# Step sizes of a selective scan kept in rings of chunks, with two double banks for B, one bank for the step projection and one feed per unit

## The chip, the cores and the metric

One Trainium2 chip, all 8 cores, one launch. Each core computes half the rows of one of four samples; no core talks to another. The metric is the device time of the slowest core in microseconds (us), as the median of several runs. The kernel is a chain of stages with a barrier between them; the change touches one stage, the selective scan (function `scans`).

## The reference, cut to what matters

The last layer of the network runs a selective scan over a map of 192 channels in four directions `k` (rows forward, columns forward, rows backward, columns backward). For each direction and channel, with four states:

```python
def step(h, inp):
    dt_t, u_t, B_t, C_t = inp
    dA = jnp.exp(dt_t[..., None] * A)
    h = dA * h + dt_t[..., None] * B_t[:, :, None, :] * u_t[..., None]
    ...
```

`dt` is the softplus of a projection from rank 12 plus a bias, `u` the channel's input, `B` and `C` come from another projection, and the output is the sum over states of `C` times `h`, plus a skip term, summed over the four directions.

## The kernel before, in words

**Tiles.** A core holds the whole 56x56 map (N = 3136 positions) of its sample, 128 partitions at a time, and needs the scan's output only for its own 28 rows. There are two channel tiles `u`: tile 0 has 128 channels, tile 1 the last 64 channels twice (states 0 and 1 in the lower half, 2 and 3 in the upper). The map is cut into chunks of CH = 448 positions (8 rows or 8 columns); RCH = 4 chunks cover the rows that a core outputs. A *section* is one pair (u, k); `SECTIONS` (L3511) orders them (0,0), (0,2), (0,1), (0,3), (1,2), (1,1), (1,3), (1,0). A section has 7 chunks, or 4 where k = 0. A *unit* `j` is a chunk and two states: 2 units for each chunk of tile 0, 1 for tile 1, 75 units in all. Sections with odd k run by columns. The units of row sections beyond the output rows (6 in section (0,2), 3 in (1,2)) are scanned but not read.

**The work of a unit**, in the order in which data flow:

- PE `spread_b` (L3629): two rows of B, each broadcast over the partitions by a matmul into a PSUM bank; three banks `pB` in turn, so that a bank is free when the scan two steps of the ring earlier is done. `spread_c` (L3635) does the same for C into `pC`.
- ScalarE `decay` (L3714): two exponentials of `dt` times A into `da`, issued two units ahead.
- VectorE `feed` (L3784): two multiplications, one for each bank, of the step input `dtu` into `pB` in place. `scan` (L3794): two scans of 448 elements each (L3810). `read` (L3812): one multiplication of both states with C (L3820 by columns, half the elements; L3822 by rows).
- PE `add` (L3641): sums the two products and, at the last unit of a chunk, the skip term (L3656) or the sum so far (L3663) into `pY`; ScalarE `evacuate` (L3726) copies it out.

**The step sizes.** For each chunk PE `step` (L3599) projects `dtt` into one of two banks `pD`; ScalarE `parts` (L3691) takes relu (L3702) and abs (L3703) of it, `softened` (L3705) exp and ln of the abs (L3710, L3712); GpSimd adds the two to `dt` (L3854) and multiplies it with the input to `dtu` (L3864). For tile 1, from its second section on, VectorE takes the relu (`relu`, L3824, L3832) in place of ScalarE. `dt` and `dtu` are whole maps, two of each, for two sections in turn: while a section is scanned, the next section's step sizes are made, one chunk for each unit in tile 0 and two in tile 1, beginning with the section (`making`, L3561). For column sections the writes go through a turned view (`turned`, L3549), with a stride of 56 elements. A section's decays wait until all of its chunks are made.

**Order.** Nothing reorders: each engine runs its program in the order written. PE: all 4 steps of the first section, then `spread_b(0)`; then, for each unit j, `spread_b(j+1)`, `spread_c(j)`, `add(j-1)`, and the steps due. VectorE: `scan(j)`, `feed(j+1)`, `read(j)`, the relus due. ScalarE: `decay(j+2)`, `evacuate(j-2)`, the step sizes due (and, in the first section, L3689, a turned copy of B and C). SP only loads and stores.

Of the kernel before, what the change touches and what calls it, by code (L numbers as in the profile page):

```python
# [18 lines left out]
N = H * W  # L19
G = 96  # L20
NCH = 7
# [3424 lines left out]
def scans(nc, xc, dts, bcs, dt_wT, vec, sel, ident, ys):  # L3446
# [4 lines left out]
    with ExitStack() as ctx:  # L3451
# [18 lines left out]
        dt = [sb(f"s_dt{i}", [128, N]) for i in range(2)]  # L3470
        dtu = [sb(f"s_dtu{i}", [128, N]) for i in range(2)]
# [5 lines left out]
        pB = [pt(f"s_pb{i}") for i in range(3)]  # L3477
        pC = pt("s_pc", 2)
        pY = pt("s_py")
        pD = [pt(f"s_pd{i}") for i in range(2)]  # L3480
# [40 lines left out]
        made = [sum(CHUNKS[:s]) for s in range(NS + 1)]  # L3521
# [21 lines left out]
        def span(c, n=CH):  # L3543
            return slice(c * CH, c * CH + n)
# [16 lines left out]
        def making(r, lag, s):  # L3561

            if s + 1 == NS:
                return range(0)
            size = start[s + 1] - start[s]
            per = 1 if size == 2 * NCH else 2
            return range(max(0, per * (r - lag)), min(CHUNKS[s + 1], per * (r - lag + 1)))

# [25 lines left out]
        def _(pe):  # L3594
# [4 lines left out]
            def step(s, c):  # L3599
                u, k = SECTIONS[s]  # L3600
                n = made[s] + c
                if n >= 2:
                    pe.wait_ge(step_evac, n - 1)
                if n - 2 >= made[KD + 1]:
                    pe.wait_ge(relu_done, n - 1 - made[KD + 1])
                pe.matmul(pD[n % 2][:, 0, 0:CH], wd[:, k, 128 * u:128 * u + 128], dtt[:, span(c)], start=True, stop=True).then_inc(step_done, 1)  # L3606
# [22 lines left out]
            def spread_b(j):  # L3629
                for e in range(2):  # L3630
                    if 2 * j + e >= 3:
                        pe.wait_ge(scanned, 2 * j + e - 2)
                    spread(j, e, pB[(2 * j + e) % 3][:, 0, :], 0).then_inc(b_spread, 1)
# [32 lines left out]
            for c in range(CHUNKS[0]):  # L3666
                step(0, c)
            spread_b(0)
            for j in range(NJ):
                s = units[j][0]  # L3670
                if j + 1 < NJ:
                    spread_b(j + 1)
                if is_read[j]:
                    spread_c(j)
                if j and is_read[j - 1]:
                    add(j - 1)
                for c in making(j - start[s], 0, s):
                    step(s + 1, c)
# [3 lines left out]
        def _(a):  # L3682
# [8 lines left out]
            def parts(s, c):  # L3691

                u, k = SECTIONS[s]
                n = made[s] + c
                if s >= 2:
                    a.wait_ge(dtu_ready, made[s - 1])
                    a.wait_ge(decay_ready, start[s - 1])
                    a.wait_ge(b_used, 2 * start[s - 1])
                a.wait_ge(step_done, n + 1)
                put = lambda t: turned(t[:, :])[:, 8 * c:8 * c + 8, :] if k % 2 else img(t[:, span(c)])  # L3700
                if s <= KD:
                    a.activation(put(dt[s % 2]), img(pD[n % 2][:, 0, 0:CH]), ACT.Relu, bias=db[:, u, k:k + 1])  # L3702
                a.activation(put(dtu[s % 2]), img(pD[n % 2][:, 0, 0:CH]), ACT.Abs, bias=db[:, u, k:k + 1]).then_inc(step_evac, 1)  # L3703

            def softened(s, c):  # L3705
                k = SECTIONS[s][1]
                e = turned(dtu[s % 2][:, :])[:, 8 * c:8 * c + 8, :] if k % 2 else dtu[s % 2][:, span(c)]
                n = made[s] + c + 1
                a.wait_ge(step_evac, n)
                a.activation(e, e, ACT.Exp, scale=-1.0).then_inc(exp_taken, 1)  # L3710
                a.wait_ge(exp_taken, n)
                a.activation(e, e, ACT.Ln, bias=1.0).then_inc(log_taken, 1)  # L3712

            def decay(j):  # L3714
                s, c, pr = units[j]
                u, k = SECTIONS[s]
                if j >= 4:
                    a.wait_ge(scanned, 2 * (j - 3))
                a.wait_ge(dt_ready, c + 1 if s == 0 else made[s + 1])
                n = scan_size(s, c)  # L3720
                for e in range(2):
                    at = NST * k + 2 * pr + e if u == 0 else KD * NST + 2 * k + e
                    last = a.activation(da[j % 4][:, e, 0:n], dt[s % 2][:, span(c, n)], ACT.Exp, scale=al[:, at:at + 1])  # L3723
                last.then_inc(decay_ready, 1)
# [19 lines left out]
            for c in range(CHUNKS[0]):  # L3744
                parts(0, c)
                softened(0, c)
                if c == 1:
                    a.wait_ge(a_ready, 2)
                    decay(0)
                    decay(1)  # L3750
            for j in range(NJ):
                s = units[j][0]
                r = j - start[s]
                wide = start[s + 1] - start[s] == 2 * NCH
                if j + 2 < NJ:
                    decay(j + 2)
                if j >= 2 and last_of[j - 2]:
                    evacuate(j - 2)
                if wide:
                    for c in making(r, 2, s):  # L3760
                        softened(s + 1, c)
                for c in making(r, 1, s):
                    parts(s + 1, c)
                if not wide:
                    for c in making(r, 1, s):
                        softened(s + 1, c)
                if s == 0 and r >= 1:
                    column(r - 1)
# [4 lines left out]
        def _(v):  # L3773
# [10 lines left out]
            def feed(j):  # L3784
                s, c, pr = units[j]
                n = scan_size(s, c)
                if pr == 0:
                    v.wait_ge(dtu_ready, made[s] + steps[s].index(c) + 1)
                for e in range(2):
                    b = pB[(2 * j + e) % 3][:, 0, 0:n]  # L3790
                    v.wait_ge(b_spread, 2 * j + e + 1)
                    v.tensor_tensor(b, dtu[s % 2][:, span(c, n)], b, ALU.mult).then_inc(b_used, 1)  # L3792

            def scan(j):  # L3794
# [5 lines left out]
                v.wait_ge(decay_ready, j + 1)  # L3800
                if j >= 4 and reads[j - 3]:
                    v.wait_ge(c_used, reads[j - 3])
                if before_at >= 0:
                    v.wait_ge(scanned, 2 * (before_at + 1))
                for e in range(2):
                    state = 0.0
                    if before_at >= start[s]:
                        state = h[before_at % 4][:, e, 0:1] if back else h[before_at % 4][:, e, CH - 1:CH]
                    v.wait_ge(b_used, 2 * j + e + 1)
                    v.tensor_tensor_scan(along(h[j % 4][:, e, 0:n]), along(da[j % 4][:, e, 0:n]), along(pB[(2 * j + e) % 3][:, 0, 0:n]), state, ALU.mult, ALU.add).then_inc(scanned, 1)  # L3810
# [13 lines left out]
            def relu(s, c):  # L3824

                k = SECTIONS[s][1]
                n = made[s] + c
                v.wait_ge(dtu_ready, made[s - 1])
                v.wait_ge(decay_ready, start[s - 1])
                v.wait_ge(step_evac, n + 1)  # L3830
                put = turned(dt[s % 2][:, :])[:, 8 * c:8 * c + 8, :] if k % 2 else img(dt[s % 2][:, span(c)])
                v.tensor_scalar(put, img(pD[n % 2][:, 0, 0:CH]), db[:, 1, k:k + 1], 0.0, ALU.add, ALU.max).then_inc(relu_done, 1)  # L3832

            feed(0)
            for j in range(NJ):
# [5 lines left out]
                s = units[j][0]  # L3841
                if s >= KD:
                    for c in making(j - start[s], 1, s):
                        relu(s + 1, c)

        @block.gpsimd
        def _(p):
            def step_size(s, c):
                k = SECTIONS[s][1]
                put = lambda t: turned(t[:, :])[:, 8 * c:8 * c + 8, :] if k % 2 else t[:, span(c)]  # L3850
                p.wait_ge(log_taken, made[s] + c + 1)
                if s > KD:
                    p.wait_ge(relu_done, made[s] + c + 1 - made[KD + 1])
                p.tensor_tensor(put(dt[s % 2]), put(dt[s % 2]), put(dtu[s % 2]), ALU.add).then_inc(dt_ready, 1)  # L3854

            def step_input(s, c):
                u, k = SECTIONS[s]
                p.wait_ge(dt_ready, c + 1 if s == 0 else made[s + 1])
# [5 lines left out]
                p.tensor_tensor(img(dtu[s % 2][:, span(c)]), img(dt[s % 2][:, span(c)]), x, ALU.mult).then_inc(dtu_ready, 1)  # L3864

            for c in steps[0]:
                step_size(0, c)
                step_input(0, c)
            for s in range(1, NS):
                for c in range(CHUNKS[s]):  # L3870
                    step_size(s, c)
                for c in steps[s]:
                    step_input(s, c)
# [332 lines left out]
```

## Time and profile before

| | us |
|---|---|
| median of 3 runs (lowest to highest) | 2266.66 (2265.76 to 2271.48) |
| the profiled execution, its own time | 2270.64 |
| its span on the slowest core, core 4 | 2268.8 |
| the spans of the other cores | 2249.7 to 2267.5 |
| TensorE busy in the span | 1781.8 (79%) |
| VectorE busy | 1533.4 (68%) |
| ScalarE busy | 1010.8 (45%) |
| GpSimd busy | 572.8 (25%) |

The span is the time from the first to the last instruction of a core; the execution's own time has some 2 us around it. The scan stage takes the stretch from 1861 to 2217 us of the span. Matmuls overlap, so a busy TensorE is not an engine at its peak; the granted clock is the share of 2.4 GHz that the TensorE got, and 0.50 is its lower level, 1.2 GHz.

### The profile page before, as it was taken

The page shows a single profiled execution, that of the slowest core. Times are in us where ns is not written, and L with a number is a line of the kernel's source. Part 1 is how long each engine was busy: PE and PEld are TensorE (multiplying, and loading weights), DVE is VectorE, ACT ScalarE, POOL GpSimd, SP SyncE. Part 2 cuts the span into 40 slices and gives each one's busy share as a digit, 9 for nine tenths or more (in the row PEclk, how much of TensorE's full clock was granted, in tenths as well). Part 3 has the DMA queues.
Part 4 walks back from the last instruction along what each step waited for, and adds up shares of the span by engine and source line. Part 5 has one row for each costly group of instructions (what it writes and reads, how often), then busy time and mean ns, then how long its engine had stood idle before and what let it go on. Part 6 is the DMA issues. An engine that isn't in the chain of part 4 may idle for free. (4 is left out here: it accounts for less than half of the span.)

```text
span 2268.8 us, 33990 instructions; the slowest of 8 cores (2249.7 to 2268.8 us)
## 1 busy us (share of the span) xinstructions
PE 1781.8 (79%) x13703; PEld 1107.7 (49%) x13703; DVE 1533.4 (68%) x2007; ACT 1010.8 (45%) x1629; POOL 572.8 (25%) x405
## 2 busy tenths in 40 slices
PE   1943699999999985999687775868887968777885
PEld 0522677777777764666443553433333323344231
DVE  5418888887887844776433795734885647888883
ACT  1312266666666652222111353225530538776852
POOL 3006334444444400000032220330001004332530
PEclk9976899999999987999888897889998987777668
DMA  9994121122212004220034442220002132000003
GB/s 276 164 158 72 18 57 26 26 44 57 33 26 43 8 12 125 93 86 21 17 125 146 130 152 67 105 73 0 0 12 85 40 110 53 1 1 15 1 1 98
DMA packets 134253, 146.15 MB, mean 64 GB/s; under 512 B 77264, under 2 KB 127020, under 8 KB 133328
## 3 DMA queue, kind: packets, MB, share of 16 engines
q1 hardware_dynamic: 116784, 112.10, 19.0%
q0 software_dynamic: 6144, 20.03, 3.2%
q10 hardware_dynamic: 11168, 11.84, 2.9%
q8 instruction: 109, 1.79, 0.3%
q14 instruction: 48, 0.39, 0.1%
HBM read 89.19 MB, written 54.73 MB: 63 GB/s over the span
## 5 line engine op out<-in xcount | busy, mean ns | idle before, releaser
L94 PE MATMUL b_pc<-b_cuth,b_wdm 128*98 128x392 f32 x1248 | 411.0, 368 | 90.0 <-POOL b_wdm L619 59.5
L624 POOL TENSOR_TENSOR b_cutl<-b_cut,b_cuth 128x868 fp32r<-128x868 f32 x72 | 253.6, 3543 | 335.7 <-ACT b_cuth L793 335.7
L94 PEld LDWEIGHTS b_pc<-b_cuth,b_wdm 128*98 128x98 f32 x1248 | 210.8, 169 | 119.8 <-POOL b_wdm L619 72.7
L94 PE MATMUL b_pc<-b_cutl,b_wdm 128*98 128x392 f32 x624 | 218.5, 350 | 0.0
L842 ACT ACTIVATE b_band<-b_psel 124x392 f32<-124x392 f32 x320 | 141.6, 497 | 70.2 <-PE b_psel L735 65.5
L3854 POOL TENSOR_TENSOR s_dt<-s_dt,s_dtu 128x448 f32<-128x448 f32 x50 | 75.5, 1515 | 309.9 <-ACT s_dtu L3712 296.4
L3810 DVE TENSOR_TENSOR_SCAN s_h<-s_da,s_h,s_pb 128x448 f32<-128x448 f32 (+1 forms) x126 | 134.1, 1105 | 0.0
L3792 DVE TENSOR_TENSOR s_pb<-s_dtu,s_pb 128x448 f32<-128x448 f32 (+1 forms) x150 | 84.3, 607 | 57.9 <-PE s_pb L3626 57.7
L820 ACT ACTIVATE b_at<-b_pbt 128x448 bf16<-128x448 bf16 x168 | 82.2, 546 | 78.8 <-PE b_pbt L715 78.8
L735 PE MATMUL b_psel<-b_at,b_sel 128*124 128x196 bf16 x704 | 99.6, 255 | 20.1 <-ACT b_band L842 13.8
L94 PEld LDWEIGHTS b_pc<-b_cutl,b_wdm 128*98 128x98 f32 x624 | 106.5, 171 | 5.5
L752 PE MATMUL b_po<-b_band,b_vt 124*32 124x112 f32 x2688 | 100.9, 277 | 1.3 <-DVE b_band L1118 1.3
L1494 ACT ACTIVATE c_hid<-c_ph,c_vec 128x448 f32<-128x448 f32 x84 | 50.1, 633 | 109.1 <-PE c_ph L94 109.1
L735 PEld LDWEIGHTS b_psel<-b_at,b_sel 128*124 128x124 bf16 x704 | 74.2, 135 | 47.1 <-ACT b_band L842 30.3
L2989 DVE SCALAR_TENSOR_TENSOR j_zc<-j_zt,kept_vec,j_zc 128x896 f32<-128x896 f32 x88 | 91.0, 1101 | 8.1 <-ACT j_zt L2930 8.1
L3606 PE MATMUL s_pd<-s_dtt,s_wd 48*128 48x448 f32 x100 | 74.0, 859 | 27.3 <-DMA s_wd<-in_dt_wT 14.6
L3723 ACT ACTIVATE s_da<-s_dt,s_vec 128x448 f32<-128x448 f32 (+1 forms) x150 | 88.7, 646 | 8.6 <-DVE s_h L3810 4.6
L793 ACT ACTIVATE b_cuth<-b_cut 128x868 fp32r<-128x868 f32 x72 | 63.8, 938 | 64.2 <-DVE b_cut L969 44.4
L752 PEld LDWEIGHTS b_po<-b_band,b_vt 124*32 124x32 f32 x2688 | 78.0, 112 | 24.8 <-issue 23.0
L94 PE MATMUL c_ph<-c_xah,c_w 128*128 128x448 f32 (+1 forms) x336 | 82.5, 390 | 4.0 <-DVE c_xal L1505 4.0
L3651 PE MATMUL s_py<-s_prod,s_idf 128*128 128x224 f32 (+1 forms) x176 | 68.4, 525 | 12.9 <-ACT s_ycol L3742 9.2
L2508 PE MATMUL e_pc<-e_at,e_diag 128*128 128x448 f32 x144 | 56.3, 554 | 23.8 <-ACT e_at L2536 23.8
(687 smaller groups left out, 4321.5 us busy)
## 6 DMA issues: line engine op xcount, KB each, us to landing
b_qk<-mid_qkvp SPq DMA_DIRECT2D x48, 240.2 KB
a_seen<-in_x_all SPq DMA_DIRECT2D x6, 1568.0 KB, 13.1
d_vt<-mid_vd SPq DMA_DIRECT2D x60, 96.0 KB
mid_qkvp<-a_out SPq DMA_DIRECT2D x21, 248.0 KB, 20.0
mid_qkvp<-a_out ACTq DMA_DIRECT2D x21, 248.0 KB, 19.1
a_x<-in_x SPq DMA_DIRECT2D x7, 672.0 KB, 15.5
c_ain<-mid_att SPq DMA_DIRECT2D x7, 672.0 KB
c_xin<-in_x SPq DMA_DIRECT2D x7, 672.0 KB
```

What stands on the lines that cost most here:

```text
L94: mm = pe.matmul(dst, rounded(w[a]), rounded(x[b]), start=start and i == 0, stop=stop and i == 2)
L624: p.tensor_tensor(rounded(cut_lo[n % 2][:, c0:c1]), cut[n % 2][:, c0:c1], cut_hi[n % 2][:, c0:c1], ALU.subtract).then_inc(inputs_cut, 1)
L735: mm = pe.matmul(selection(h, x)[0:124, sl, (c - c0) * 196:(c - c0) * 196 + 196], selt[:, sl, c, :], at[:, dp, c, 28 * hf:28 * hf + 28, :] ...
L752: mm = pe.matmul(pO[32 * g:32 * g + 32, 112 * s:112 * s + 112], vt[:, 14 * hf + 4 * s + g + d, 32 * (h % 4):32 * (h % 4) + 32], band[:, d, ...
L820: last = a.activation(at[:, dp, :, 8 * q:8 * q + 8, :], pbt[:, 448 * dp:448 * dp + 448].rearrange("p (n c i) -> p c n i", c=CL, i=NI), ACT ...
L842: a.activation(band[:, 2 * dp + sl, c0:c0 + 2, :, :, :, :].rearrange("p c t r a i -> p (c t r a i)"), selection(h, x)[0:124, sl, 0:392], A ...
L2989: v.scalar_tensor_tensor(dst, src, gw[:, t, k:k + 1], dst, ALU.mult, ALU.add).then_inc(tap_done, 1)
L3606: pe.matmul(pD[n % 2][:, 0, 0:CH], wd[:, k, 128 * u:128 * u + 128], dtt[:, span(c)], start=True, stop=True).then_inc(step_done, 1)
L3723: last = a.activation(da[j % 4][:, e, 0:n], dt[s % 2][:, span(c, n)], ACT.Exp, scale=al[:, at:at + 1])
L3792: v.tensor_tensor(b, dtu[s % 2][:, span(c, n)], b, ALU.mult).then_inc(b_used, 1)
L3810: v.tensor_tensor_scan(along(h[j % 4][:, e, 0:n]), along(da[j % 4][:, e, 0:n]), along(pB[(2 * j + e) % 3][:, 0, 0:n]), state, ALU.mult, AL ...
L3854: p.tensor_tensor(put(dt[s % 2]), put(dt[s % 2]), put(dtu[s % 2]), ALU.add).then_inc(dt_ready, 1)
```

## The change

`dt` and `dtu` become rings of 6 chunks, made one chunk at a time, each due a fixed number of units (LEAD = 4) before its first unit. Every chunk is stored in scan order: for column sections the step projection reads `dtt` through the turned view, and ScalarE, VectorE and GpSimd read and write without a stride (GpSimd still reads the input turned). `pD` is one bank. `pB` is two tiles of two banks, one for each of two units in turn, and `feed` is one multiplication of 896 elements with `dtu` broadcast over the two states. VectorE takes the relu from the first chunk of tile 1 on (25 chunks; before 18). The first section's steps are no longer made all at once.

```diff
-        dt = [sb(f"s_dt{i}", [128, N]) for i in range(2)]
-        dtu = [sb(f"s_dtu{i}", [128, N]) for i in range(2)]
+        RING, LEAD = 6, 4
+        dt = [sb(f"s_dt{i}", [128, CH]) for i in range(RING)]
+        dtu = [sb(f"s_dtu{i}", [128, CH]) for i in range(RING)]
...
-        pB = [pt(f"s_pb{i}") for i in range(3)]
+        pB = [pt(f"s_pb{i}", 2) for i in range(2)]
...
-        pD = [pt(f"s_pd{i}") for i in range(2)]
+        pD = pt("s_pd")
...
+        chunks = [(s, c) for s in range(NS) for c in steps[s]]
+        chunk_of = [chunks.index((s, c)) for s, c, _ in units]
+        first_unit = [chunk_of.index(g) for g in range(len(chunks))]
+        end_unit = first_unit[1:] + [NJ]
+        starting = {j: g for g, j in enumerate(first_unit)}
+        VECTOR_FROM = sum(CHUNKS[:KD])
...
             # PE
+            def step(g):
+                s, c = chunks[g]
                 u, k = SECTIONS[s]
+                if g:
+                    pe.wait_ge(step_evac, g)
+                if g - 1 >= VECTOR_FROM:
+                    pe.wait_ge(relu_done, g - VECTOR_FROM)
+                src = turned(dtt[:, :])[:, 8 * c:8 * c + 8, :] if k % 2 else img(dtt[:, span(c)])
+                pe.matmul(img(pD[:, 0, 0:CH]), wd[:, k, 128 * u:128 * u + 128], src, start=True, stop=True).then_inc(step_done, 1)
...
             def spread_b(j):
-                for e in range(2):
-                    if 2 * j + e >= 3:
-                        pe.wait_ge(scanned, 2 * j + e - 2)
-                    spread(j, e, pB[(2 * j + e) % 3][:, 0, :], 0).then_inc(b_spread, 1)
+                if j >= 2:
+                    pe.wait_ge(scanned, 2 * (j - 1))
+                spread(j, 0, pB[j % 2][:, 0, :], 0)
+                spread(j, 1, pB[j % 2][:, 1, :], 0).then_inc(b_spread, 1)
...
-            for c in range(CHUNKS[0]):
-                step(0, c)
+            step(0)
             spread_b(0)
+            for j in range(1, LEAD + 1):
+                if j in starting:
+                    step(starting[j])
...
-                for c in making(j - start[s], 0, s):
-                    step(s + 1, c)
+                if j + LEAD + 1 in starting:
+                    step(starting[j + LEAD + 1])
...
             # ScalarE
+            def parts(g):
+                s, c = chunks[g]
                 u, k = SECTIONS[s]
+                if g >= RING:
+                    a.wait_ge(dtu_ready, g - RING + 1)
+                    a.wait_ge(decay_ready, end_unit[g - RING])
+                    a.wait_ge(b_used, end_unit[g - RING])
+                a.wait_ge(step_done, g + 1)
+                if g < VECTOR_FROM:
+                    a.activation(dt[g % RING][:, :], pD[:, 0, 0:CH], ACT.Relu, bias=db[:, u, k:k + 1])
+                a.activation(dtu[g % RING][:, :], pD[:, 0, 0:CH], ACT.Abs, bias=db[:, u, k:k + 1]).then_inc(step_evac, 1)
...
+                if j + LEAD in starting:
+                    parts(starting[j + LEAD])
+                    softened(starting[j + LEAD])
...
             # VectorE
             def feed(j):
-                if pr == 0:
-                    v.wait_ge(dtu_ready, made[s] + steps[s].index(c) + 1)
-                for e in range(2):
-                    b = pB[(2 * j + e) % 3][:, 0, 0:n]
-                    v.wait_ge(b_spread, 2 * j + e + 1)
-                    v.tensor_tensor(b, dtu[s % 2][:, span(c, n)], b, ALU.mult).then_inc(b_used, 1)
+                g = chunk_of[j]
+                v.wait_ge(dtu_ready, g + 1)
+                b = pB[j % 2][:, :, 0:n]
+                v.wait_ge(b_spread, j + 1)
+                v.tensor_tensor(b, dtu[g % RING][:, 0:n].rearrange("p (o n) -> p o n", o=1).broadcast_to([128, 2, n]), b, ALU.mult).then_inc(b_used, 1)
...
+                if starting.get(j + LEAD, 0) >= VECTOR_FROM:
+                    relu(starting[j + LEAD])
...
             # GpSimd
+            for g in range(len(chunks)):
+                step_size(g)
+                step_input(g)
```

## Rows read from the trace of the kernel before

**Rows 1.** The page, its first line.

```profile
span 2268.8 us, 33990 instructions; the slowest of 8 cores (2249.7 to 2268.8 us)
```

**Rows 2.** Who waited for whom, VectorE, 1866 to 2217 us.

```profile
DVE s_pb L3792 <- PE s_pb L3626: 57.7, 26, 14.1
```

**Rows 3.** Stretches by section, (1,2) in two: us; busy PE, PEld, DVE, ACT, POOL; clock.

```profile
1879.40:1917.21 37.81, 32.05 (x76) 13.10 (x75) 29.15 (x40) 33.69 (x61) 21.34 (x20) 0.75 0.10 24
1917.21:1974.15 56.94, 40.42 (x102) 16.54 (x101) 50.84 (x65) 45.97 (x64) 21.93 (x14) 0.73 0.00 1
1974.15:2030.67 56.52, 41.95 (x143) 23.21 (x142) 51.82 (x71) 44.23 (x63) 21.95 (x14) 0.82 0.00 1
2030.67:2086.72 56.05, 43.21 (x142) 24.75 (x141) 51.69 (x71) 33.91 (x63) 15.64 (x14) 0.72 0.00 0
2086.72:2108.85 22.13, 17.33 (x38) 7.02 (x39) 16.65 (x23) 15.66 (x20) 6.43 (x4) 0.50 0.09 37
2108.85:2127.88 19.03, 12.67 (x42) 4.17 (x40) 14.67 (x18) 12.95 (x18) 13.31 (x10) 0.61 0.00 1
2127.88:2167.33 39.45, 33.71 (x114) 12.31 (x112) 32.61 (x43) 32.05 (x44) 19.77 (x13) 0.67 0.00 0
2167.33:2200.84 33.51, 31.46 (x115) 14.02 (x112) 28.29 (x40) 18.18 (x35) 13.24 (x12) 0.58 0.00 1
```

**Rows 4.** Timeline of VectorE: start, us, line, tiles, count.

```profile
1902.36 1.13 DVE L3792 TENSOR_TENSOR s_pb<-s_dtu,s_pb 128x448 f32<-128x448 f32 x2
1903.40 1.08 DVE L3822 TENSOR_TENSOR s_prod<-s_h,s_pc 128x896 f32<-128x896 f32 x1
1904.40 2.17 DVE L3810 TENSOR_TENSOR_SCAN s_h<-s_da,s_h,s_pb 128x448 f32<-128x448 f32 x2
...
1920.78 1.14 DVE L3792 TENSOR_TENSOR s_pb<-s_dtu,s_pb 128x448 f32<-128x448 f32 x2
1921.82 2.06 DVE L3810 TENSOR_TENSOR_SCAN s_h<-s_da,s_pb 128x448 f32<-128x448 f32 x2
```

**Rows 5.** Tiles s_pd, s_dt and s_bcc: ns shortest/median/longest, first and last start.

```profile
L3703 ACT ACTIVATE s_dtu<-s_pd,s_vec x50: 617/1046/1107, 1872.6 to 2184.4; 128x448 f32<-128x448 f32 x50
L3832 DVE TENSOR_SCALAR s_dt<-s_pd,s_vec x18: 674/1024/1050, 2097.5 to 2187.1; 128x448 f32<-128x448 f32 x18
L3854 POOL TENSOR_TENSOR s_dt<-s_dt,s_dtu x50: 1125/1810/1827, 1874.6 to 2188.5; 128x448 f32<-128x448 f32 x50
L3689 ACT ACTIVATE s_bcc<-s_bct x7: 1002/1026/1041, 1889.9 to 1917.4; 96x448 bf16<-96x448 bf16 x7
```

**Rows 6.** Timeline of PE in section (1,3), clock 0.50.

```profile
2170.32 0.96 PE L3626 MATMUL s_pb<-s_bcc,s_sel 96*64 96x448 bf16 x4
2171.06 0.59 PE L3626 MATMUL s_pc<-s_bcc,s_sel 96*64 96x224 bf16 x4
2171.44 1.70 PE L3651 MATMUL s_py<-s_prod,s_fold 128*64 128x224 f32 x4
2173.07 1.01 PE L3663 MATMUL s_py<-s_ycol,s_idf 64*64 64x224 f32 x2
2174.00 3.35 PE L3606 MATMUL s_pd<-s_dtt,s_wd 48*128 48x448 f32 x4
2177.28 0.96 PE L3626 MATMUL s_pb<-s_bcc,s_sel 96*64 96x448 bf16 x4
```

**Rows 7.** Timeline of PE, row units at the low clock, and two steps at the high one.

```profile
2122.61 3.25 PE L3651 MATMUL s_py<-s_prod,s_fold 128*64 128x448 f32 x4 [2.92 <-ACT s_ycol L3742]
2125.79 1.68 PE L3656 MATMUL s_py<-s_xt,s_skip 64*64 64x448 f32 x2
...
2134.81 1.77 PE L3606 MATMUL s_pd<-s_dtt,s_wd 48*128 48x448 f32 x4
```

**Rows 8.** Timeline of the stage's start, all engines.

```profile
1878.73 1.30 PE L3626 MATMUL s_pb<-s_bct,s_sel 96*128 96x448 bf16 x3 [1.29 <-DMA s_bct<-mid_bcs]
...
1882.45 1.14 DVE L3792 TENSOR_TENSOR s_pb<-s_dtu,s_pb 128x448 f32<-128x448 f32 x2
```

More of the change, by code:

```diff
@@ L3520, in scans @@
         start = [next(j for j in range(NJ) if units[j][0] == s) for s in range(NS)] + [NJ]
-        made = [sum(CHUNKS[:s]) for s in range(NS + 1)]
+        chunks = [(s, c) for s in range(NS) for c in steps[s]]
[4 more added lines that the diff above has]
+        VECTOR_FROM = sum(CHUNKS[:KD])
         is_read = [SECTIONS[s][1] % 2 == 1 or c < RCH for s, c, _ in units]
@@ L3559, in lower @@
             return t.rearrange("p e (w h) -> p e w h", h=OR)
[L3561 to L3567, printed above, removed]
         @block.sync
@@ L3597, in _ @@
             pe.wait_ge(dts_loaded, 32)
-            def step(s, c):
+            def step(g):
+                s, c = chunks[g]
                 u, k = SECTIONS[s]
[L3601 to L3606, printed above, removed]
+                if g:
[4 more added lines that the diff above has]
+                pe.matmul(img(pD[:, 0, 0:CH]), wd[:, k, 128 * u:128 * u + 128], src, start=True, stop=True).then_inc(step_done, 1)
             def spread(j, e, bank, bc):
@@ L3689, in column, with softened @@
                 a.activation(img(bcc[:, span(c)]), turned(bct[:, :])[:, 8 * c:8 * c + 8, :], ACT.Copy).then_inc(bcc_ready, 1)
-            def parts(s, c):
+            def parts(g):
+                s, c = chunks[g]
                 u, k = SECTIONS[s]
[L3694 to L3709, printed above, removed]
+                if g >= RING:
[6 more added lines that the diff above has]
+                a.activation(dtu[g % RING][:, :], pD[:, 0, 0:CH], ACT.Abs, bias=db[:, u, k:k + 1]).then_inc(step_evac, 1)
+            def softened(g):
+                e = dtu[g % RING][:, :]
+                a.wait_ge(step_evac, g + 1)
                 a.activation(e, e, ACT.Exp, scale=-1.0).then_inc(exp_taken, 1)
-                a.wait_ge(exp_taken, n)
+                a.wait_ge(exp_taken, g + 1)
                 a.activation(e, e, ACT.Ln, bias=1.0).then_inc(log_taken, 1)
@@ L3718, in decay @@
                     a.wait_ge(scanned, 2 * (j - 3))
-                a.wait_ge(dt_ready, c + 1 if s == 0 else made[s + 1])
+                g = chunk_of[j]
+                a.wait_ge(dt_ready, g + 1)
                 n = scan_size(s, c)
@@ L3722, in decay @@
                     at = NST * k + 2 * pr + e if u == 0 else KD * NST + 2 * k + e
-                    last = a.activation(da[j % 4][:, e, 0:n], dt[s % 2][:, span(c, n)], ACT.Exp, scale=al[:, at:at + 1])
+                    last = a.activation(da[j % 4][:, e, 0:n], dt[g % RING][:, 0:n], ACT.Exp, scale=al[:, at:at + 1])
                 last.then_inc(decay_ready, 1)
@@ L3742, in evacuate @@
                 a.activation(put, got, ACT.Copy).then_inc(y_evac, 1)
[L3744 to L3750, printed above, removed]
+            parts(0)
+            softened(0)
+            a.wait_ge(a_ready, 2)
+            decay(0)
+            decay(1)
+            for j in range(1, LEAD):
+                if j in starting:
+                    parts(starting[j])
+                    softened(starting[j])
             for j in range(NJ):
@@ L3753, in _ @@
                 r = j - start[s]
-                wide = start[s + 1] - start[s] == 2 * NCH
                 if j + 2 < NJ:
@@ L3758, in _ @@
                     evacuate(j - 2)
[L3759 to L3766, printed above, removed]
+                if j + LEAD in starting:
+                    parts(starting[j + LEAD])
+                    softened(starting[j + LEAD])
                 if s == 0 and r >= 1:
@@ L3786, in feed @@
                 n = scan_size(s, c)
-                if pr == 0:
-                    v.wait_ge(dtu_ready, made[s] + steps[s].index(c) + 1)
-                for e in range(2):
-                    b = pB[(2 * j + e) % 3][:, 0, 0:n]
-                    v.wait_ge(b_spread, 2 * j + e + 1)
-                    v.tensor_tensor(b, dtu[s % 2][:, span(c, n)], b, ALU.mult).then_inc(b_used, 1)
+                g = chunk_of[j]
+                v.wait_ge(dtu_ready, g + 1)
+                b = pB[j % 2][:, :, 0:n]
+                v.wait_ge(b_spread, j + 1)
+                v.tensor_tensor(b, dtu[g % RING][:, 0:n].rearrange("p (o n) -> p o n", o=1).broadcast_to([128, 2, n]), b, ALU.mult).then_inc(b_used, 1)
             def scan(j):
@@ L3800, in scan @@
                 v.wait_ge(decay_ready, j + 1)
+                v.wait_ge(b_used, j + 1)
                 if j >= 4 and reads[j - 3]:
@@ L3808, in scan @@
                         state = h[before_at % 4][:, e, 0:1] if back else h[before_at % 4][:, e, CH - 1:CH]
-                    v.wait_ge(b_used, 2 * j + e + 1)
-                    v.tensor_tensor_scan(along(h[j % 4][:, e, 0:n]), along(da[j % 4][:, e, 0:n]), along(pB[(2 * j + e) % 3][:, 0, 0:n]), state, ALU.mult, ALU.add).then_inc(scanned, 1)
+                    v.tensor_tensor_scan(along(h[j % 4][:, e, 0:n]), along(da[j % 4][:, e, 0:n]), along(pB[j % 2][:, e, 0:n]), state, ALU.mult, ALU.add).then_inc(scanned, 1)
             def read(j):
@@ L3822, in read, with relu @@
                     v.tensor_tensor(prod[i % 3][:, :, 0:n], h[j % 4][:, :, 0:n], pC[:, :, 0:n], ALU.mult).then_inc(c_used, 1)
[L3824 to L3832, printed above, removed]
+            def relu(g):
+                k = SECTIONS[chunks[g][0]][1]
+                v.wait_ge(dtu_ready, g - RING + 1)
+                v.wait_ge(decay_ready, end_unit[g - RING])
+                v.wait_ge(step_evac, g + 1)
+                v.tensor_scalar(dt[g % RING][:, :], pD[:, 0, 0:CH], db[:, 1, k:k + 1], 0.0, ALU.add, ALU.max).then_inc(relu_done, 1)
             feed(0)
@@ L3840, in _, with step_size, step_input @@
                     read(j)
[L3841 to L3844, printed above, removed]
+                if starting.get(j + LEAD, 0) >= VECTOR_FROM:
+                    relu(starting[j + LEAD])
         @block.gpsimd
         def _(p):
[L3848 to L3856, printed above, removed]
+            def step_size(g):
+                at = dt[g % RING][:, :]
+                p.wait_ge(log_taken, g + 1)
+                if g >= VECTOR_FROM:
+                    p.wait_ge(relu_done, g + 1 - VECTOR_FROM)
+                p.tensor_tensor(at, at, dtu[g % RING][:, :], ALU.add).then_inc(dt_ready, 1)
+            def step_input(g):
+                s, c = chunks[g]
                 u, k = SECTIONS[s]
-                p.wait_ge(dt_ready, c + 1 if s == 0 else made[s + 1])
+                p.wait_ge(dt_ready, g + 1)
                 p.wait_ge(x_loaded[u], 32 * (u + 1))
@@ L3863, in step_input @@
                     x = img(xt[u][:, span(c)])
[L3864 to L3873, printed above, removed]
+                p.tensor_tensor(img(dtu[g % RING][:, :]), img(dt[g % RING][:, :]), x, ALU.mult).then_inc(dtu_ready, 1)
+            for g in range(len(chunks)):
+                step_size(g)
+                step_input(g)
 def scan_outputs(nc, x3, ys, zs, on_w, on_b, out_wT, out, stored):
```

## The prediction, made before the changed kernel was run

> **What bounds the kernel now.** I read the page first [rows 1]: the span is 2268.8 us, and the scan stage is its last long stage. Then the waits of VectorE in that stage: 57.7 us in 26 waits, nearly all of its idle time there, and every one ends at the matmul that spreads B [rows 2]. The longest, 14.1 us, is the start, where the loads are awaited. The rest should not be read as "spreading B is slow": PE runs its program in order, so that row names the last thing that PE did before VectorE could go on, and what held PE may have been a step projection, an evacuation or simply too much work. So I cut the stage into its seven long sections [rows 3], whose lengths add up to 321.4 us; the eighth, of 4 units, I leave as it is. In them VectorE is busy 29.2, 50.8, 51.8, 51.7, 31.3, 32.6 and 28.3 us, and idle 8.7, 6.1, 4.7, 4.4, 9.8, 6.8 and 5.2 us, 45.7 us in all: this is what the change can win at the most. The same rows show the second thing that counts: the granted clock of 0.50 to 0.82. At 0.58, in section (1,3), PE is busy 31.5 of 33.5 us; there PE is the bound, not a wait. VectorE bounds the stage as long as PE is at its high level; at the low level PE does.
>
> **What PE costs for a unit at the low level** [rows 6], from start to start: B 0.74, C 0.38, sum 1.63, sum so far 0.93, a step (2177.28 - 2174.00)/2 = 1.64. A column unit of tile 1 takes 3.68 without a step and 5.32 with one. A column unit of tile 0 has half a so-far and half a step: 4.04. A row unit has twice the C and a sum of 3.18 and a skip of 1.60 [rows 7]: 7.9 in tile 1, 6.3 in tile 0. At the high level a step is 1.77/2 = 0.89 [rows 7], about half, and so I take the rest.
>
> **The change, part by part.**
>
> *One feed per unit.* Two feeds last 1.04 from start to start, the one multiplication of 896 elements that the trace shows, the row read, 1.00 [rows 4]. The gain is 0.04 in each of 75 units, 3.0 us. The scan now waits for the whole feed just ahead of it. Where no read stands between (9 units), the overlap of 0.10 that rows 4 show (1920.78 + 1.14 against 1921.82) is lost: 0.9 us. Bounds: 0 and 0.2 each. A unit of VectorE is then feed 1.0, scan 2.1 (2.17 less an overlap), read 0.6 or 1.0, and the relu.
>
> *Contiguous step sizes.* The turned forms go: ScalarE's 1.05 becomes 0.62, GpSimd's 1.81 becomes 1.13, VectorE's relu 1.02 becomes 0.67 [rows 5]. On ScalarE and GpSimd this costs or wins nothing directly; it empties ScalarE, which was full in (0,0) and busy 32.1 of 39.5 us in (1,1) [rows 3]. VectorE's relus: before 14 of 1.02 and 4 of 0.67, 17.0 us; after 25 of 0.67, 16.8. They move, though: +2.7 in (0,3), -2.4 in (1,2) and (1,1), +2.0 in (1,3).
>
> *Turned reads by PE.* 28 of the 50 steps now read with a stride of 224 bytes. No row shows PE doing so. The nearest is ScalarE's turned read, 1.03 for 448 elements [rows 5] against 0.62: 0.41 more for each pass. A step is two matmuls, so the bounds are 0 and 0.82 more for a step, or 1.64 if each matmul reads its columns twice. A gain is excluded, as the same columns are computed. I take 0, the end that is nearer: ScalarE's turned read takes at most 1.03/448 = 2.3 ns for an element, with the fixed part of the instruction in it, and a step's matmul at the low level takes 0.82/448 = 1.8 ns for a column anyway; at the high level, where it needs less, PE has slack.
>
> The Trainium skill, Advanced Engine Details and Errata, section Memory Cachelines, says that reading another 16-byte line of SBUF at every access brings a penalty; this speaks against the turned read, and is a rival below. The trace agrees for ScalarE, 1.03 against 0.62 [rows 5]; no row shows it for PE.
>
> *Rings.* Nothing waits for a whole section any more. The ring's own waits (`decay_ready`, `b_used`, `dtu_ready` of six chunks before) are met at least two units early, and I cost them at nothing; if VectorE ran more than two units behind ScalarE they would hold ScalarE's next decays. The steps are spread: one for every two units in tile 0, one for each in tile 1. They also come later: PE does 9 instead of 7 in (0,3), 6 instead of 4 in (1,3), and 4 + 3 instead of 7 + 4 at the start. No DMA is moved, and SP's queue is the same.
>
> *One bank for the projection.* In tile 1 the step waits for the VectorE relu of the chunk before, and behind it in PE's queue stand the next unit's B, C and sums. After the relu comes step 1.68, B 0.96, then the feed, while VectorE has a scan of 2.1: at the low level VectorE stands 0.6 in every such unit, at the high level not.
>
> *Start.* B of unit 0 awaits its load until 1878.73 [rows 8]; behind it now stand steps 1 and 2, and step 2 needs ScalarE's relu and abs of step 1. B of unit 1 ends at 1878.73 + 0.93 + 1.75 + 1.25 + 1.75 + 0.96 = 1885.4, where the feed of unit 1 started at 1882.45 [rows 8]: 2.9 late, of which 2.5 are idle.
>
> **The sum**, by sections, with the clock as it is in [rows 3] (its share at the high level is (clock - 0.5)/0.5), because the change neither adds nor removes much PE work:
> - (0,0): VectorE 28.9, start 2.5, the first row units at the low level 1.5, the two half-size units 1.5: 34.4 (before 37.8).
> - (0,2): 50.8; two half reads 0.4 each, and one and a half row units at the low level, 2.2 each, since the long unread stretch leaves PE idle: 54.9 (56.9).
> - (0,1): VectorE 51.2; PE at the low level 14 x 4.04 = 56.6 in 0.36 of it: 53.1 (56.5).
> - (0,3): 53.8; PE 14 x 4.27 = 59.8 in 0.56: 57.2 (56.1).
> - (1,2): three unread units of 3.9 + 0.6, 13.4; four read ones 28.9 at the low and 18.7 at the high level, clock 0.61: 26.7. Together 40.1 (41.2).
> - (1,1): VectorE 29.9, PE 7 x 5.32 = 37.2 in 0.66: 34.7 (39.5).
> - (1,3): VectorE 30.0, PE 6 x 5.32 + 3.68 = 35.6 in 0.84: 34.7 (33.5).
>
> After 309.1, before 321.4: 12.3 less, and the first feed 0.3 later: 12 us. So of 45.7 us of idle time most comes back as PE work, not as waits. The profiled execution takes 2270.64, 1.8 more than its span and 4.0 more than the median of the three runs: 2258.6 for it, 2255 for the median.
>
> **Rivals.**
> 1. *PE stays at the high level.* For it: steadier work, and in (0,1) a clock of 0.82 with PE busy 42.0 of 56.5. Against it: 0.50 to 0.67 in tile 1 although PE was busy 85 to 94% of (1,1) and (1,3). Then VectorE bounds: its work of 288 less the last section's (some 273 in these sections), start and half units 5.5, 4 for the rest: 282, 39 less, 2228. Half of it gives 2241.
> 2. *No change.* PE sinks to the low level in more of it, as the double steps that kept it dense are gone: (0,1) and (0,3) whole at 4.04 and 4.27 cost 6.1 more, (1,1), (1,3) and the read units of (1,2) 5.6: 2267. That the change does not do what it says belongs here too: if the rows 2 waits were only the excess of PE work, spreading it frees nothing.
> 3. *Slower: the turned reads.* Place: the step matmuls of sections with odd k. Price 1.64 each; 14 in tile 0, nearly half of them where PE bounds, and 14 in tile 1, three quarters: 17 on the path, 28 us, 2283. For it: every engine that rows 5 show with a stride pays for it. Against it: a matmul in 32 bits passes its columns slowly. It decides from 12/17 = 0.7 us for a step, where the gain is gone; from 1.1 on the kernel is slower by over 0.3%.
>
> **How the numbers follow.** A measurement of this kernel tells 0.3%, 6.8 us, from no change. The forecast has 0.45; its own range is 2246 to 2263 by the bounds of the single terms, and about 0.06 of it is within 0.3%. Rival 1 has 0.18, rival 2 0.21, rival 3 0.16. Faster 0.39 + 0.18 = 0.57, same 0.06 + 0.21 = 0.27, slower 0.16. The range leaves out the better half of rival 1 and the worse half of rival 3: 2236 to 2280.
>
> **What would show it.** Right: VectorE's waits for B fall from 57.7 us to some 50 with the start's 14, fewer long ones and more of 0.5 to 1 us in tile 1; feeds of 1.08; relus, abs, exp and ln near 0.6; the first scans some 3 us late; PE busy nearly all of (1,1) and (1,3). The steps in turned sections tell rival 3 by their mean at equal clock, the clock by section tells rivals 1 and 2. Wrong: ScalarE or GpSimd named as releasers of feed or scan, or a ring wait holding ScalarE.

## The result and the profile after

The ratio of the kernel after to the kernel before is 0.990, 95% interval [0.987, 0.993]: 22 us less, where 12 were forecast; 2244 us for the median, just below the range of 2246 to 2263 and within the wider one. (Of its four executions two, with the cores of one die at a lower granted clock, are left out of this; the other two took 2249.27 and 2235.01 us.) The profiled one took 2249.27 us. In it the scan stage, from the first feed to the last read, takes 309.3 us (median of the eight cores, 308.5 to 310.4); in the profile of before it took 336.6. These 27 us of the stage are the change; the stages ahead vary from core to core.

The page of after, its first line and the line of the step projection:

```profile
span 2247.5 us, 33968 instructions; the slowest of 8 cores (2215.7 to 2247.5 us)
...
L3605 PE MATMUL s_pd<-s_dtt,s_wd 48*128 48x448 f32 x100 | 86.4, 954 | 32.2 <-DVE s_dt L3825 16.7
```

Who waited for whom, VectorE, in the stage:

```profile
DVE s_pb L3787 <- PE s_pb L3625: 37.4, 23, 15.9
DVE s_pb L3787 <- POOL s_dtu L3855: 1.4, 2, 0.7
```

The 37.4 us contain 15.9 at the start. The second line, step sizes that come late for two feeds of (1,3), is one that the prediction named as a sign of being wrong; it is 1.4 us.

Stretches by section, columns as in [rows 3], (1,2) in one piece, the eighth section last:

```profile
1885.69:1917.70 32.01, 29.30 (x72) 11.38 (x72) 28.49 (x31) 25.09 (x42) 9.84 (x9) 0.74 0.09 21
1917.70:1969.03 51.33, 38.64 (x103) 15.41 (x102) 50.12 (x50) 37.83 (x67) 17.87 (x16) 0.77 0.00 1
1969.03:2019.73 50.70, 43.81 (x141) 20.80 (x140) 50.70 (x58) 34.35 (x63) 17.47 (x14) 0.88 0.00 1
2019.73:2073.83 54.10, 46.25 (x143) 23.43 (x143) 52.23 (x61) 35.07 (x64) 19.29 (x16) 0.78 0.00 1
2073.83:2111.14 37.31, 30.86 (x82) 11.20 (x81) 29.36 (x32) 22.20 (x38) 16.48 (x14) 0.56 0.06 22
2111.14:2147.15 36.01, 33.83 (x117) 11.71 (x114) 30.48 (x36) 23.89 (x43) 17.36 (x14) 0.81 0.00 1
2147.15:2180.35 33.20, 28.51 (x114) 11.23 (x112) 29.68 (x35) 23.74 (x44) 16.73 (x14) 0.82 0.00 1
2180.35:2196.11 15.76, 13.04 (x61) 4.65 (x57) 15.62 (x18) 5.16 (x10) 2.27 (x2) 0.95 0.00 1
```

The first seven add up to 294.7 us, 26.7 less than [rows 3]. VectorE is busy 271.1 of them (before 275.7) and idle 23.6 (before 45.7). Tile 0 is almost pure VectorE work now: 6.6 us idle in four sections, none in (0,1). Tile 1 keeps 17.0.

In tile 0 of the kernel before, a part of the waits that end at PE began at ScalarE. A stretch of (0,2), columns as in [rows 3], and what stands behind it:

```profile
1934.88:1957.77 22.89, 13.21 (x34) 5.18 (x32) 20.24 (x26) 22.73 (x31) 8.74 (x5) 0.65 0.00 1
```

```profile
1957.21 0.56 ACT L3742 ACTIVATE s_ycol<-s_py 128x224 f32<-128x224 f32 x1
1957.83 3.35 PE L3651 MATMUL s_py<-s_prod,s_idf 128*128 128x448 f32 x4 [4.04 <-ACT s_ycol L3742]
1961.59 1.16 DVE L3792 TENSOR_TENSOR s_pb<-s_dtu,s_pb 128x448 f32<-128x448 f32 x2 [3.43 <-PE s_pb L3626]
```

ScalarE is busy 22.73 of 22.89 us, its evacuation comes late, PE stands 4.04 for it, and the next B stands behind the sums that were held up. In the four sections PE stood 17.9 us for ScalarE before, and 4.8 after. Smaller turned writes and steps spread over more units both relieve ScalarE; no run took the two apart.

### The profile page after: what moved, and what is told of

Same layout as the page of the kernel before. It is cut to its first block and busy times, and to the rows that moved or that the text cites. A ratio compares the mean times of both kernels' runs of the same rounds, so it can differ in the third digit from the quotient of the medians.

```text
span 2247.5 us, 33968 instructions; the slowest of 8 cores (2215.7 to 2247.5 us)
## 1 busy us (share of the span) xinstructions
PE 1792.3 (80%) x13703; PEld 1114.0 (50%) x13703; DVE 1530.0 (68%) x1939; ACT 976.6 (43%) x1622; POOL 555.7 (25%) x405
## 5 line engine op out<-in xcount | busy, mean ns | idle before, releaser
L94 PE MATMUL b_pc<-b_cuth,b_wdm 128*98 128x392 f32 x1248 | 418.4, 374 | 77.9 <-POOL b_wdm L619 48.9
L94 PEld LDWEIGHTS b_pc<-b_cuth,b_wdm 128*98 128x98 f32 x1248 | 217.4, 174 | 106.3 <-POOL b_wdm L619 62.2
L3844 POOL TENSOR_TENSOR s_dt<-s_dt,s_dtu 128x448 f32<-128x448 f32 x50 | 56.6, 1133 | 307.9 <-ACT s_dtu L3711 239.1
L3605 PE MATMUL s_pd<-s_dtt,s_wd 48*128 48x448 f32 x100 | 86.4, 954 | 32.2 <-DVE s_dt L3825 16.7
L3787 DVE TENSOR_TENSOR s_pb<-s_dtu,s_pb 128x896 f32<-128x896 f32 (+1 forms) x75 | 79.6, 1062 | 38.8 <-PE s_pb L3625 37.4
L3650 PE MATMUL s_py<-s_prod,s_idf 128*128 128x224 f32 (+1 forms) x176 | 63.2, 492 | 3.8 <-ACT s_yrow L3742 2.6
```

The costliest lines, as they stand in the source:

```text
L94: mm = pe.matmul(dst, rounded(w[a]), rounded(x[b]), start=start and i == 0, stop=stop and i == 2)
L3605: pe.matmul(img(pD[:, 0, 0:CH]), wd[:, k, 128 * u:128 * u + 128], src, start=True, stop=True).then_inc(step_done, 1)
L3787: v.tensor_tensor(b, dtu[g % RING][:, 0:n].rearrange("p (o n) -> p o n", o=1).broadcast_to([128, 2, n]), b, ALU.mult).then_inc(b_used, 1)
```

## Why tile 1 still waits, as the trace shows it

VectorE and PE where (1,2) begins, at the low clock (timelines of the two engines):

```profile
2073.83 1.10 DVE L3787 TENSOR_TENSOR s_pb<-s_dtu,s_pb 128x896 f32<-128x896 f32 x1 [1.01 <-PE s_pb L3625]
2074.83 0.61 DVE L3815 TENSOR_TENSOR s_prod<-s_h,s_pc 128x448 f32<-128x448 f32 x1
2075.36 0.68 DVE L3825 TENSOR_SCALAR s_dt<-s_pd,s_vec 128x448 f32<-128x448 f32 x1
2075.96 2.05 DVE L3805 TENSOR_TENSOR_SCAN s_h<-s_da,s_pb 128x448 f32<-128x448 f32 x2
2079.01 1.09 DVE L3787 TENSOR_TENSOR s_pb<-s_dtu,s_pb 128x896 f32<-128x896 f32 x1 [1.00 <-PE s_pb L3625]
```

```profile
2076.19 1.83 PE L3605 MATMUL s_pd<-s_dtt,s_wd 48*128 48x448 f32 x2 [0.47 <-DVE s_dt L3825]
2077.95 0.96 PE L3625 MATMUL s_pb<-s_bct,s_sel 96*64 96x448 bf16 x4
```

The relu ends at 2076.04, the step starts at 2076.19, B stands behind it, and the feed starts 1.00 late. This is the chain that the prediction priced at 0.6 for a unit at the low level and at nothing at the high one. Now PE and VectorE in (1,1), where B takes 0.57, the high level (2123.70 on), after two other steps:

```profile
2054.64 1.02 PE L3605 MATMUL s_pd<-s_dtt,s_wd 48*128 48x448 f32 x2
...
2090.72 1.96 PE L3605 MATMUL s_pd<-s_dtt,s_wd 48*128 48x448 f32 x2 [1.94 <-DVE s_dt L3825]
...
2123.70 1.86 PE L3605 MATMUL s_pd<-s_dtt,s_wd 48*128 48x448 f32 x2 [1.01 <-DVE s_dt L3825]
2125.49 0.57 PE L3625 MATMUL s_pb<-s_bcc,s_sel 96*64 96x448 bf16 x4
```

```profile
2126.17 1.10 DVE L3787 TENSOR_TENSOR s_pb<-s_dtu,s_pb 128x896 f32<-128x896 f32 x1 [0.52 <-PE s_pb L3625]
```

The turned step takes 1.86 here, little less than at the low level (1.96 at 2090.72); a step read along the rows takes 1.02 at the high level (2054.64). So the chain is 1.86 + 0.57 against a scan of 2.1, and VectorE stands 0.5 there too.

## Experiments

The theory at the outset: the order in tile 1 (relu, step, B) is what is left. The rival: PE at its low level has too much to do, and any order only moves the wait. All ratios are to the kernel before on the same chip; "stage" is the median of the eight cores, first feed to last read.

**The step one place later.** PE issues step j + 4 behind B of unit j + 1, its relu long done.

```diff
                     spread_b(j + 1)
+                if j + LEAD in starting:
+                    step(starting[j + LEAD])
...
-                if j + LEAD + 1 in starting:
-                    step(starting[j + LEAD + 1])
```

> The step projection is issued one place later on PE: behind the next unit's B and ahead of C. Theory (order): in tile 1 of the changed kernel VectorE stands about 0.9 us before each of some 20 feeds, 19 us in all, because on PE the step waits for VectorE's relu and the next B stands behind it; so here these waits go, about 15 us less than the changed kernel (2249 in its profiled run, so 2234, ratio to before 0.985). Rival (clock): PE is short of time in tile 1 at its low level, whatever the order: the waits move to C or to the relu, and the time stays within 4 us of the changed kernel.

0.9894 [0.9871, 0.9917], stage 315 us: no gain. VectorE's waits in tile 1 (2069.95 to 2178.49) and sections (1,1) and (1,3), columns as above:

```profile
DVE s_prod L3815 <- PE s_pc L3625: 13.8, 12, 1.3
DVE s_prod L3817 <- PE s_pc L3625: 2.6, 2, 1.4
DVE s_pb L3787 <- PE s_pb L3625: 1.1, 1, 1.1
```

```profile
2101.84:2138.62 36.78, 36.78 (x113) 11.49 (x113) 30.65 (x35) 23.82 (x43) 16.73 (x14) 0.72 0.00 1
2138.62:2178.49 39.87, 39.87 (x113) 14.23 (x114) 30.71 (x35) 23.22 (x42) 16.95 (x15) 0.50 0.00 1
```

The wait for B is gone, and nearly as much, 16.4 us, is waited for C at the read. PE never stands in either section; (1,3) takes 39.9 at 0.50, 6.7 more than after at 0.82. The order theory alone falls.

**Less work for PE, alone and with the new order.** The sum so far of tile 1 is left out (18 matmuls; the expectation's 21 counts three too many), once in the order of after, once with the step one place later.

```diff
-                        mm = pe.matmul(y, idf[part, part], so_far, start=False, stop=True)
+                        if u == 0:
+                            mm = pe.matmul(y, idf[part, part], so_far, start=False, stop=True)
```

> The changed kernel without the 21 matmuls that add the sum so far in tile 1 (its rows then hold the last section's sum only); PE has 0.93 us less to do for each of these units at its low level. The wait theory (step behind VectorE's relu, B behind the step): these matmuls are not in that chain, so VectorE still stands about 1.0 us ahead of the feeds, 14 to 19 us in tile 1, and the time is within 4 us of the changed kernel. The work theory (PE at its low level has more to do than VectorE): the idle time falls by 0.9 us for a unit, to under 6 us, and the time by 10 to 14 us.

> Both edits: the step one place later (behind the B of the unit after the next chunk's, where its relu is long done) and no sum so far in tile 1. With the step moved alone, PE was busy all of section (1,3), 39.7 of 39.7 us at clock 0.50, 5.68 us for a unit; without the sum 4.75, 33.2 us for a section. If wait and work are two limits close together, only this one frees VectorE: idle in tile 1 under 6 us, sections of 30 to 33 us, 8 to 14 us below the changed kernel. If there is a third limit, idle stays over 10 us.

> The changed kernel once more, beside the next three on one chip. Both theories: ratio to before 0.985 to 0.993, scan stage 306 to 314 us, VectorE idle 15 to 19 us in the three sections of tile 1.

| | sum so far kept | left out |
|---|---|---|
| order of after | 0.9892, stage 309.6, idle 17.0 | 0.9908, stage 313.9, idle 20.9 |
| step one place later | 0.9894, stage 315.2, idle 18.2 | 0.9835, stage 302.7, idle 8.1 |

Idle is what VectorE stands in the three long sections of tile 1, the median of the eight cores. Either edit alone gives nothing, both together 13 us: two limits of nearly the same length lie one behind the other, a chain of about 5.2 us for a unit (two feeds at 2073.83 and 2079.01) and PE's work of 39.87/7 = 5.7 at the low level. The clock differs between the cells: (1,3) has 0.82 in the order of after with the sum kept, and 0.50 on all or most cores of the other three. At that one level it takes 36.7 us where the chain is kept and the sum left out (7 x 5.2), 39.9 where the chain is cut and the sum kept, and 32.3 with both edits, which shows both limits. That leaving out the sum gains nothing in the order of after lies in part at the lower clock. The 8.1 that remain are above the 6 expected. (1,1) and (1,3) with both edits:

```profile
2103.06:2136.12 33.06, 32.62 (x104) 11.12 (x104) 30.25 (x35) 23.79 (x43) 16.64 (x14) 0.74 0.00 1
2136.12:2168.43 32.31, 32.31 (x100) 13.41 (x98) 29.97 (x36) 23.15 (x42) 16.95 (x15) 0.50 0.00 0
```

**Every relu on ScalarE**, in the order of after: the chain is cut, the work on PE stays.

```diff
-        VECTOR_FROM = sum(CHUNKS[:KD])
+        VECTOR_FROM = len(chunks)
```

> The relu of tile 1 (and of the section ahead of it) on ScalarE as in the first sections: VectorE has 0.67 us less in each of 25 units, 17 us, and the step waits for ScalarE alone. The wait theory: the chain is gone and VectorE has less to do, 12 to 17 us below the changed kernel. The work theory: PE's 5.7 us for a unit at the low level stay, sections of tile 1 stay at 35 to 40 us, what VectorE saves there becomes idle time, and only section (0,3) gains its 9 x 0.67 = 6 us: 3 to 7 us below.

0.9847 [0.9817, 0.9877], stage 298.2: 10 us below the kernel after, between the two theories. (0,3), (1,2) and (1,1) of one core:

```profile
2006.79:2057.02 50.23, 43.68 (x149) 22.39 (x148) 50.23 (x58) 38.25 (x71) 19.84 (x17) 0.88 0.00 1
2057.02:2084.98 27.96, 24.66 (x73) 8.23 (x74) 24.95 (x27) 23.32 (x42) 16.01 (x14) 0.68 0.07 30
2084.98:2126.10 41.12, 41.12 (x116) 14.87 (x113) 26.33 (x29) 27.67 (x50) 17.40 (x14) 0.58 0.00 1
```

(1,2), whose first three units need no C and no sum, was bound by the chain: 28.0 instead of 37.3, of which 4.4 are relus that VectorE no longer does; the work theory had not seen the rest. (1,1) is bound by PE and gives 5 us back on this core: 41.1, PE busy all of it, while VectorE needs 26.3. On the eight cores it takes 33.7 to 41.1, at clocks of 0.79 to 0.58.

**The step's read.** The sections by column read the input of their steps in the order of the rows, so that their step sizes are those of other positions.

```diff
-                src = turned(dtt[:, :])[:, 8 * c:8 * c + 8, :] if k % 2 else img(dtt[:, span(c)])
+                src = img(dtt[:, span(c)])
```

> The steps of the column sections read their input without the stride, so that the step sizes of these sections are of other positions; nothing else is changed. Theory: a turned step takes 1.8 us at either clock and a plain one 0.9 at the high and 1.7 at the low; this is off the path in tile 0, and in tile 1 it shortens the wait ahead of each feed by up to 0.9 where the clock is high: 3 to 8 us less than the changed kernel. Rival (turned reads): they cost on the path in tile 0 too, 15 us or more.

0.9888 [0.9861, 0.9916], stage 307.0, 2.3 less; the ratios, 0.990 and 0.9892 for the kernel after, do not show so small a gain. The step's matmuls of the whole stage, shortest, median and longest in ns, here:

```profile
L3605 PE MATMUL s_pd<-s_dtt,s_wd x100: 536/640/1112, 1882.7 to 2179.1; 48*128 48x448 f32 x100
```

The median of one was 1002 in the kernel after. Section (1,1) falls to 32.0 to 33.7 us on the eight cores, and (1,3) rises to 34.2 at a clock of 0.65 instead of 0.82.

**The start.** Steps 1 and 2 ahead of the first B.

```diff
             step(0)
-            spread_b(0)
             for j in range(1, LEAD + 1):
                 if j in starting:
                     step(starting[j])
+            spread_b(0)
```

> Steps 1 and 2 stand ahead of the first B on PE, in place of behind it. Theory: the first B waits for its load anyway, so the 2.5 us that VectorE stands before its second feed go: 2 to 3 us less than the changed kernel. Rival: the start is set by the load of x or by ScalarE, and nothing changes.

0.9883 [0.9865, 0.9901], stage 307.2. The 2.5 idle us ahead of the second feed are gone on all eight cores, and the first feed comes 20.3 instead of 17.8 us (medians) after the clearing of the weights begins: the delay moved to the front, and the time is that of the kernel after.

**One part alone.** The rings with the three banks for B, two feeds and two step banks of before; and the kernel after with two feeds:

> The rings and their order are kept; B goes back to three banks in turn with two feeds, and the step projection to two banks. Theory (rings): the rings give most of the gain, and two step banks take away the wait of the step for the relu just ahead; feeds cost 3 us more, and at the low clock the third B bank is short in units with a step, some 6 us; in all 2240 to 2250, no slower than the changed kernel. Rival (banks): the four banks for B are what let VectorE run without a wait in tile 0; then at least half of the gain is lost, 2258 or more.

> The changed kernel with two feeds of 448 elements for each unit in place of one of 896, the rings and banks as they are. By the prediction's term (0.04 us for a unit less, and the overlap of feed and scan lost in the 9 unread units, which the trace of the changed kernel shows as 0.18 each): about 2 us more where VectorE bounds (50 units of tile 0), none in tile 1, where VectorE waits for PE. Section (0,1) 50.9 to 51.5 us against 50.4 to 50.7. The rival, that the one feed costs more than it saves by making the scan wait for both halves: section (0,1) shorter than 50.4.

Rings alone: 0.9855 [0.9833, 0.9877], stage 304.8 (299.7 to 314.7): the whole gain of the change is there without its banks. VectorE stands 11.8 us in the three long sections of tile 1 (median), against 17.0, which points at the one step bank of the change as a loss; it was not tried by itself. Its cores differ by the clock: (1,3) takes 37.7 us at 0.52 on one core and 33.9 at 0.67 on another. In tile 0 VectorE hardly stands with three banks either: 51.7 of 51.8 us in (0,1) and 52.9 of 52.9 in (0,3) on one core. The rival, that the four banks do this, falls. Two feeds: 0.9925 [0.9897, 0.9953], stage 314.9, 5.3 more than the same kernel with one feed. Of these, 4.0 are VectorE's work in the seven sections (274.8 against 270.9, medians); section (0,1) of the slowest core is 51.57, all VectorE, against 50.70. The intervals of the two ratios overlap, so that the time alone does not show it.

**The limits taken away together.** The relus on ScalarE, and the sum so far added by GpSimd (36 additions, not 42) from a buffer into which ScalarE evacuates:

```diff
-                        mm = pe.matmul(y, idf[part, part], so_far, start=False, stop=True)
...
+                    a.activation(ytmp[adds[j] % 2][part, 0:n], pY[part, 0, 0:n], ACT.Copy).then_inc(y_evac, 1)
...
+                p.tensor_tensor(put, got, so_far, ALU.add).then_inc(y_added, 1)
```

> The changed kernel with every relu on ScalarE, and the sum so far added by GpSimd instead of PE: ScalarE evacuates a section's sum into a buffer, GpSimd adds it to the rows so far (42 additions, by the rows of its other work 1.1 to 1.3 us each). The work theory: PE's unit of tile 1 falls from 5.68 to 4.75 us at the low level; sections (1,1) and (1,3) 28 to 33.5 us instead of 29 to 41, ratio to before 0.978 to 0.982. The rival, that GpSimd or ScalarE takes PE's place (GpSimd busy 25 of 30 us of a section, the step sizes late): idle time of VectorE ahead of feeds or scans that ends at GpSimd or ScalarE, ratio 0.984 or above.

> The same two edits on the rings alone (three banks for B, two feeds, two step banks). The work theory: as the kernel before it within 3 us, 0.976 to 0.983, since with so little work on PE the banks no longer matter. If the one step bank still costs something there, this one is the faster by over 4 us.

> The rings alone (three banks for B, two feeds, two step banks), with every relu on ScalarE. VectorE has 0.67 us less in 25 units; no wait of the step for VectorE is left. The work theory: PE at its low level still sets sections (1,1) and (1,3), 33 to 40 us at a clock under 0.7 and PE busy all of them, so only (0,3) gains, 6 us, and (1,2) some 3: ratio to before 0.980 to 0.985. The wait theory: 0.975 to 0.979, with VectorE's idle time in tile 1 under 6 us.

On the kernel after: 0.9786 [0.9754, 0.9819], stage 290.2, faster than both kernels. On the rings alone: 0.9803 [0.9751, 0.9855], stage 295.2, which the intervals do not tell from it. Rings alone with only the relus moved: 0.9833 [0.9799, 0.9866], in the work theory's range. The sections (1,1) and (1,3) of the best kernel, core 0:

```profile
2083.36:2111.41 28.05, 27.77 (x108) 8.53 (x105) 25.83 (x29) 26.42 (x50) 18.95 (x18) 1.00 0.00 1
2111.41:2136.52 25.11, 21.14 (x99) 7.73 (x98) 25.11 (x29) 24.67 (x50) 21.11 (x22) 1.00 0.00 1
```

and core 2 in the same execution:

```profile
2082.05:2115.59 33.54, 33.54 (x106) 12.46 (x103) 26.35 (x28) 27.41 (x51) 20.41 (x19) 0.64 0.00 0
2115.59:2147.78 32.19, 32.19 (x102) 13.49 (x99) 25.89 (x29) 25.70 (x50) 21.13 (x22) 0.50 0.00 1
```

One program, one run: at the high level VectorE is the bound, 25.1 of 25.1, at the low level PE is, 32.2 of 32.2. GpSimd, at 21 of these, is not.

## Why the prediction was right in its direction and short in its size

- *The bound.* PE bounds at its low level, VectorE at its high one: shown by the two cores above, for tile 1.
- *Tile 0, the step that failed.* The sum charged PE's excess for the whole share of a section at the low level: 199.6 us for the four sections, measured 188.1, which is 11.5 of the 14.4 us by which the seven sections came out shorter. Of the 11.5, 8.3 are idle time that did not come and 3.2 are work that VectorE did not have. Slices of 7 us in (0,1) show why:

```profile
1976.20:1983.30 7.10, 5.93 (x23) 2.64 (x22) 7.10 (x9) 5.00 (x10) 2.26 (x2) 1.00 0.00 1
1983.30:1990.50 7.20, 7.20 (x20) 4.20 (x20) 7.20 (x9) 4.96 (x10) 2.73 (x3) 0.55 0.00 0
1990.50:1997.60 7.10, 5.79 (x23) 2.73 (x21) 7.10 (x9) 4.47 (x9) 2.00 (x2) 0.98 0.02 3
```

The low level lasts some two units there; PE is busy all of that slice, VectorE does not stand, and PE has slack again in the next. PE's lag stays within the lead that it has over VectorE, with the new banks and, in the run with the rings alone, with three. In the kernel before a section of 14 units had a step in each of its first seven and none in the others: there VectorE stood 3.1 and 4.4 us in the first halves of (0,1) and (0,3), 1.6 and 0 in the second. Only (0,3), where PE did not stand for ScalarE, shows the excess of PE by itself: 27.75 us busy of the 30.35 of its first half, at a clock of 0.61. In (0,1) and (0,2), by the trace, 9.1 of the 10.8 us of waits began at ScalarE, as the rows of (0,2) above show for one. So the prediction, which let the contiguous forms win nothing on ScalarE, also missed where part of the gain came from; no run took these forms apart from the spreading of the steps.
- *The clock as before.* On the slowest cores it held in tile 0 within 0.06 and in (1,2), but (1,1) and (1,3) had 0.81 and 0.82 instead of 0.67 and 0.58. (Four other cores had 1.00 in (0,1) and 0.72 in (1,1).) (1,2) came out 2.8 us below its forecast and (1,3) 1.5; in (1,3) PE was busy 28.5 of 33.2 us, not nearly all. This clock came again in the second run of the kernel after, but small edits lose it: without the sum so far the same section had 0.50 and 36.7 us.
- *One bank.* Mechanism and place right, the size off: 1.0 for a unit at the low level instead of 0.6, and 0.5 instead of none at the high level.
- *Turned reads.* The term of 0 nearly held at the low level (1.96 for a turned step, 1.83 for a plain one) and failed at the high level: 0.84 more (1.86 against 1.02), by which PE has no slack in (1,1), 36.0 instead of the 34.7 forecast. In the stage, with the clock that came, they cost about 2.3 us, not the 28 of rival 3. The Trainium skill, Advanced Engine Details and Errata, section Memory Cachelines, warns of such reads; the trace agrees for PE at the high level, and by little, 0.13 us for a step, at the low one.
- *One feed.* 4.6 us less VectorE work instead of 2.1, of which the run with two feeds shows 4.0; the overlap lost is 0.18 a unit instead of 0.10, but the pitch fell to 0.98. *Contiguous sizes* as forecast: relu 0.68, abs 0.63, GpSimd 1.13. *Start* as forecast: 2.48 idle, forecast 2.5.
- Rival 1 came true in part: VectorE bounds tile 0, though PE did not stay at its high level there, and (1,1) and (1,3) had more of the high level, which no term of the forecast had foreseen. Rivals 2 and 3 did not come.

Open: what sets the level from core to core in one and the same program, and how the gain of tile 0 divides between spread steps and contiguous forms.

## What to carry to other kernels

Price a matmul at each clock level by itself, and ask how many units the low level lasts against how far the engine runs ahead. Where a wait names an engine that works in order, look what that engine stood for. Where taking a wait away moves it to the next instruction, two limits may be of nearly one length: test both edits together before dropping either, and compare sections of one clock. Then take work off the engine that sinks, to one that has room, rather than reorder it.

## What was not expected of the hardware

A 32-bit matmul pair that reads its columns with a stride of 224 bytes took 1.96 us at the low clock and still 1.86 at the high one, while the plain one goes from 1.83 to 1.02. And how busy PE is does not tell its clock: 0.50 in (1,3) with PE busy 39.87 of 39.87 us, 0.82 in the kernel after with 28.51 of 33.20, and 1.00 in (1,1) of the best kernel with 27.77 of 28.05.
